# Adding the mirrored rows' even part on VectorE instead of GpSimd, with one tap behind each VectorE step

**Trace summary.** How to read it: one execution, slowest core, us unless ns; L and a number is a source line. 1 busy time by engine, 2 the same in 40 slices (tenths; PEclk the granted TensorE clock), 3 DMA queues, 4 the chain that set the end, 5 groups by cost and what they waited for, 6 DMA issues and landing times.

```text
span 3568.6 us, 45781 instructions
## 1 busy us (share of the span) xinstructions
PE 3199.1 (90%) x17184; PEld 2352.7 (66%) x17184; DVE 2837.0 (79%) x3465; ACT 1919.3 (54%) x3091; POOL 434.3 (12%) x264
## 2 busy tenths in 40 slices
PE   5599998989989899899999989899898998989979
PEld 4357586675866758576575766758667585775848
DVE  6779787797877888787797877978779787788843
ACT  4555746556464563655546465564655646456452
POOL 0002020020201203011020200202012030110202
PEclk9799999999999999999999999999999999999989
DMA  4347566565665665656466565666556666565566
GB/s 143 98 161 225 189 196 199 166 207 193 201 194 172 211 203 183 218 179 202 162 222 191 190 198 167 214 194 206 188 172 204 207 191 196 176 202 188 189 184 200
DMA packets 539354, 676.37 MB, mean 190 GB/s; under 512 B 46944, under 2 KB 440320, under 8 KB 539136
## 3 DMA queue, kind: packets, MB, share of 16 engines
q1 hardware_dynamic: 539136, 673.46, 59.4%
HBM read 404.90 MB, written 268.44 MB: 189 GB/s over the span
## 4 chain that ended last, share of the span: by engine, by line
DVE 48%; PE 36%; ACT 9%; issue 6%; DMA 1%; SPq 0%; DVEq 0%; ACTq 0%
DVE xr L974 28%; PE pslot L531 24%; DVE xs L1182 8%; PE pgram L694 3%; PE pslot L574 2%; DVE fxl L961 2%; PE pslot L612 2%; ACT fxh L750 2%; DVE fxl L1168 2%; ACT xr L763 2%; PE pslot L680 2%; DVE Z L1117 2%; DVE Z L1115 2%; ACT padded L755 2%; PE pslot L727 1%
## 5 line engine op out<-in xcount | busy, mean ns | idle before, releaser
L974 DVE SCALAR_TENSOR_TENSOR xr<-padded,dw_sb,xr 128x1024 f32<-128x1024 f32 x1024 | 1447.5, 1463 | 1.5
L516 POOL TENSOR_TENSOR xs<-xs,turned 128x512 f32<-128x512 f32 (+1 forms) x256 | 433.1, 1692 | 3125.3 <-ACT turned L838 3099.8
L837 ACT ACTIVATE turned<-pslot 128x504 f32<-128x504 f32 (+1 forms) x256 | 148.2, 579 | 695.1 <-PE pslot L531 695.1
L1182 DVE SCALAR_TENSOR_TENSOR xs<-pslot,po_b,xs 128x512 f32<-128x512 f32 x512 | 358.6, 740 | 161.0 <-PE pslot L531 161.0
L961 DVE TENSOR_TENSOR fxl<-xs,fxh 128x1024 fp32r<-128x1024 f32 x256 | 306.0, 1218 | 213.3 <-ACT fxh L750 213.2
L750 ACT ACTIVATE fxh<-xs 128x1024 fp32r<-128x1024 f32 x256 | 267.6, 1057 | 362.4 <-PE pslot L531 361.0
L531 PE MATMUL pslot<-fxh,wrh 128*128 128x512 f32 x1024 | 421.9, 412 | 39.8 <-DVE fxl L961 39.4
L531 PE MATMUL pslot<-fxh,pwh 128*128 128x512 f32 x1024 | 425.9, 416 | 0.0
L531 PE MATMUL pslot<-fxl,pwh 128*128 128x512 f32 x1024 | 414.7, 405 | 0.0
L531 PE MATMUL pslot<-fxh,pwl 128*128 128x512 f32 x1024 | 412.6, 403 | 0.0
L531 PE MATMUL pslot<-fxl,wrh 128*128 128x512 f32 x1024 | 407.8, 398 | 0.0
(11 more groups left out here) (104 smaller groups left out, 5042.6 us busy)
## 6 DMA issues: line engine op xcount, KB each, us to landing
xs<-in_x SPq DMA_DIRECT2D x128, 1024.0 KB, 5.9
xs<-in_x SPq DMA_DIRECT2D x480, 256.0 KB, 3.9
out_y<-xs SPq DMA_DIRECT2D x480, 256.0 KB, 2.8
rows_to_columns<-staged SPq DMA_DIRECT2D x256, 256.0 KB, 3.8
cols<-rows_to_columns SPq DMA_DIRECT2D x128, 512.0 KB, 3.5
columns_to_rows<-staged SPq DMA_DIRECT2D x128, 512.0 KB, 3.0
pix<-columns_to_rows SPq DMA_DIRECT2D x128, 512.0 KB, 4.8
xs<-in_x SPq DMA_DIRECT2D x32, 192.0 KB, 4.8
```

Of the source, the lines that this page charges most:

```text
L516: nc.gpsimd.tensor_tensor(own, own, turned[:, half, :, 0:S * n], ALU.add).then_inc(even_in[half][i % 2], 1)
L837: nc.scalar.activation(dst[:, :, 0:n, 1:S], src[:, :, 3:(3 - n if n < 4 else None):-1, S - 1:0:-1], ACT.Copy)
L974: nc.vector.scalar_tensor_tensor(out=conv_out(t, j), in0=conv_view(t, j, tap), scalar=dw_sb[:, t, tap:tap + 1], in1=conv_out(t, j), op0=AL ...
L1182: add = nc.vector.scalar_tensor_tensor(out=xs[:, i % 2, o, :], in0=pslot[:, k, CH * m:CH * (m + 1)], scalar=po_b[:, o:o + 1], in1=xs[:, i ...
```

**Old kernel.**

- median of the runs: 3568.39 us
- the profiled execution, its own time: 3570.74 us
- its span: 3568.6 us
- TensorE matmuls busy: 3199.1 us (90%)
- VectorE busy: 2837.0 us (79%)
- ScalarE busy: 1919.3 us (54%)
- GpSimd busy: 434.3 us (12%), of which 433.1 us the 256 additions of `turned` (1692 ns each)
- VectorE taps, 1024 of them: 1447.5 us, 1463 ns each
- chain that ended last: VectorE 48%, TensorE 36%, ScalarE 9%; the taps alone 28%

**Computes.**

```python
xr = einsum('bchw,oc->bohw', x, reduce_w) + reduce_b      # 512 -> 256 channels
xr = conv3x3_depthwise(xr, dw_w) + dw_b
xr = relu(batch_norm(xr))
fft_feat = fft2(xr, norm='ortho')
qkv = fft_feat.reshape(B, 8 heads, 32, H*W)
attn = softmax(((qn @ qn^T) * temperature).real)           # qn: qkv over its norm
out = ifft2(attn @ qkv.real, norm='ortho').real
g = sigmoid(gate_w2 @ relu(gate_w1 @ mean(xr)))
fwm = ifft2(fft_feat * fft2(g * xr)).real
y = einsum('bchw,oc->bohw', concat([out, fwm]), post_w) + post_b + x
```

**Change tried.** The 256 additions of `turned` go from GpSimd's list to VectorE's, at the units E0 and E1 of each chunk, as tensor_tensor of the same shape. The four semaphores for them become one. The taps of the output stage, of which one stood behind P0 and mostly three behind P1, now stand one behind each of E1, D4, P0 and P1 (none behind E1 of chunk 0 and D4 of chunks 0 and 1); there are 29 of them in the stage as before. `middle_rows`, the preparation of the next image's first rows, stays behind P1 of chunk 6, now ahead of the tap there.

```diff
-CONV_PER_POST = [1, 2] + [1, 3] * 6 + [1, 1]
+POST_TAPS = {"E1": 1, "D4": 1, "P0": 1, "P1": 1}
...
+def post_taps(u):
+
+    kind, i = u
+    return 0 if i == 0 and kind in ("E0", "E1") or kind == "D4" and i < 2 else POST_TAPS.get(kind, 0)
+
+
 def conv_before(p):
 
-    return min(sum(CONV_EARLY.values()) + sum(CONV_PER_POST[:p]), CONV_OPS * NCONV)
+    order = unit_order(True)
+    at = order.index((f"P{p % 2}", p // 2)) if p < 2 * NCH else len(order)
+    return min(sum(CONV_EARLY.values()) + sum(post_taps(u) for u in order[:at]), CONV_OPS * NCONV - ROW_TAPS)
...
 (GpSimd's list)
-            def batch(b):
-                for i in range(NCH):
-                    n = 3 if i == 0 else 4
-                    for half in range(2):
-                        own = xs[:, i % 2, 2 * half:2 * half + 2, CH // 2:CH // 2 + S * n]
-                        pool.wait_ge(res_full[half][i % 2], res_count(i, b))
-                        pool.wait_ge(even_out, 2 * i + half + 1 + 2 * NCH * b)
-                        nc.gpsimd.tensor_tensor(own, own, turned[:, half, :, 0:S * n],
-                                                ALU.add).then_inc(even_in[half][i % 2], 1)
...
 (ScalarE, E0 and E1)
-                                act.wait_ge(even_in[half][(i - 1) % 2], (i - 1) // 2 + 1 + NCH // 2 * b)
+                                act.wait_ge(even_in, 2 * i + half - 1 + 2 * NCH * b)
...
 (VectorE)
+                def conv_post(u):
+
+                    for _ in range(post_taps(u)):
+                        conv_step(early[0], conv_base, centre_base, below)
+                        early[0] += 1
+
+                def add_mirrored(i, half):
+
+                    n = 3 if i == 0 else 4
+                    dve.wait_ge(res_full[half][i % 2], res_count(i, b))
+                    dve.wait_ge(even_out, 2 * i + half + 1 + 2 * NCH * b)
+                    own = xs[:, i % 2, 2 * half:2 * half + 2, CH // 2:CH // 2 + S * n]
+                    nc.vector.tensor_tensor(own, own, turned[:, half, :, 0:S * n], ALU.add).then_inc(even_in, 1)
+
                 for u in (order_last if last else order):
                     kind, i = u
+                    if kind in ("E0", "E1"):
+                        add_mirrored(i, int(kind[1]))
+                        if not last:
+                            conv_post(u)
...
-                        dve.wait_ge(even_in[half][i % 2], i // 2 + 1 + NCH // 2 * b)
+                        dve.wait_ge(even_in, 2 * i + half + 1 + 2 * NCH * b)
...
-                        if not last:
-                            p = 2 * i + half
-                            for n in range(conv_before(p), conv_before(p + 1)):
-                                conv_step(n, conv_base, centre_base, below)
-                            if p == 2 * NCH - 3:
-                                middle_rows(b + 1)
+                        if not last and (kind, i) == ("P1", NCH - 2):
+                            middle_rows(b + 1)
+                    if not last:
+                        conv_post(u)
```

More of the change, by code:

```diff
@@ L297, in build @@
         even_out = sem("even_out")
-        even_in = [[sem(f"even_in{h}{k}") for k in range(2)] for h in range(2)]
+        even_in = sem("even_in")
         small = sem("small")
@@ L507, in _ @@
             nc.gpsimd.memset(ones[:], 1.0).then_inc(cleared, 1)
-            def batch(b):
-                for i in range(NCH):
-                    n = 3 if i == 0 else 4
-                    for half in range(2):
-                        own = xs[:, i % 2, 2 * half:2 * half + 2, CH // 2:CH // 2 + S * n]
-                        pool.wait_ge(res_full[half][i % 2], res_count(i, b))
-                        pool.wait_ge(even_out, 2 * i + half + 1 + 2 * NCH * b)
-                        nc.gpsimd.tensor_tensor(own, own, turned[:, half, :, 0:S * n],
-                                                ALU.add).then_inc(even_in[half][i % 2], 1)
-            for b in range(B):
-                batch(b)
         @block.tensor
@@ L1186, in batch @@
                         add.then_inc(emptied[k], 1)
-                        if not last:
-                            p = 2 * i + half
-                            for n in range(conv_before(p), conv_before(p + 1)):
-                                conv_step(n, conv_base, centre_base, below)
-                            if p == 2 * NCH - 3:
-                                middle_rows(b + 1)
+                        if not last and (kind, i) == ("P1", NCH - 2):
+                            middle_rows(b + 1)
+                    if not last:
+                        conv_post(u)
                 assert count[0] == SMALL_PER, count
-                assert last or early[0] == sum(CONV_EARLY.values())
+                assert last or early[0] == CONV_OPS * NCONV - ROW_TAPS, early
             for b in range(B - 1):
```

**Effect.** Slower: a run takes 0.62% more time than it did.

The kernel became slower: 3585.51 us (median of 8 runs, 3582.41 to 3588.88) against 3563.73 us before, measured beside it (8 runs, 3549.72 to 3573.65). The ratio is 1.0062, with a 95% interval of 1.0043 to 1.0081. The profiled execution has a span of 3580.5 us.

A forecast was written before the change was run, and what follows sets the result against it. VectorE was taken to bound the output stage, TensorE close behind. Six chunks lose about 2.9 us an image, the last returns 2 to 3; net 0.4, 6 us over 15 images: 3574 us, 8 in 10 between 3543 and 3608.

The forecast's parts named there:

- E1: Unit of each output-stage chunk where TensorE was said to wait only 0.28 us for VectorE's additions before the change.
- the likeliest outcome: Whole kernel: a time within 0.3% of the kernel before, chance 0.37; faster 0.29, slower 0.34.
- VectorE sets the pace before, with TensorE close behind: Output stage before: chunks every 10.80 us, VectorE never idle between; removing VectorE work alone gains at most about 0.3 us.
- The disturbance by GpSimd: Output stage: three taps last 5.73 us, one alone 1.19 us; about 2.1 us a chunk are lost while GpSimd adds.
- the price of two additions: Output stage, VectorE: two additions of some 0.68 us or a little less add about 1.3 us a chunk.
- The loop of 11.26 us: Output stage, VectorE: 4.95 us waiting, three steps of 1.31 and two taps of 1.19; about 2.9 us an image lost.
- What the last chunk gives back: Last chunk: three taps ahead of it shrink to one; VectorE some 3 us earlier, TensorE gets 2 to 3 us.
- The net: Output stage: loss over six chunks less the last chunk's return, about 0.4 us an image, 6 us over 15 images.

**Why the prediction was right in its mechanism and short in its sum.**

The prediction was 3574 us, with the likeliest outcome a time within 0.3% of the kernel before, and a range from 3543 to 3608 us. Measured were 3585.51 us, inside the range, but 0.6% slower than before (interval 0.43 to 0.81%): not the outcome that was called likeliest.

**The main cause** is where the taps (the multiply-adds of the next image's convolution) stand in VectorE's list, not that VectorE makes the additions of `turned`. Each chunk of the output stage is a loop. After VectorE's additions of P1, its next step that depends on others, the low half of D4 (`fxl`), can't start for 4.96 us, as E1 and D4 on TensorE and ScalarE's copy come first. All that stands behind the low half up to P1's additions adds to that. The change put a tap there that had stood in the waiting time. With that one tap moved back behind P1 the kernel took 3534.17 us, 51 us under the changed one, and a chunk went from 11.31 to 10.67 us. With the taps spread as in the change but GpSimd still adding, it took 3584.97 us and a chunk 11.32 us, as with the whole change.

Point by point:

- **VectorE sets the pace before, with TensorE close behind: right, but TensorE is closer.** The prediction let at most 0.3 us a chunk be gained. With VectorE adding and the taps where they stood, a chunk took 10.68 us against 10.80. The kernel before shows that limit itself: its last image has no taps, and six of its chunks took 10.67 to 10.68 us. Of the 2.06 us that the three taps got shorter (5.73 to 3.67), the additions take 1.2, 0.12 are gained, and the rest became waits, 0.38 us of them for TensorE ahead of P0 and P1. That kernel took 3534.06 us, 1.0% under the kernel before.
- **The disturbance by GpSimd (2.1 us a chunk) and the price of two additions (1.3 us): right.** The same three taps lost 2.06 us, and two additions take 1.29 us. The Trainium skill, "SBUF — State Buffer", section "Who interferes with whom", says that a VectorE instruction with two SBUF inputs contends with a GpSimd instruction that reads SBUF; these taps have two such inputs, and the trace agrees.
- **The loop of 11.26 us through the waiting time, D4's low half, two taps, P0 and P1: right.** It measured 11.31 us, and six chunks cost 3.18 us an image, where 2.9 were forecast.
- **What the last chunk gives back (some 3 us): this step failed.** The prediction counted one tap left ahead of P1, the one behind P1 of chunk 6, and overlooked the one behind E1 of chunk 7, 1.19 us. Four taps stood before P1's end in the last chunk and three still do; the two additions came on top. It fell from 12.28 to 10.14 us, 2.14 us. The net is thus 1.04 us an image, 15.6 us in all, and not 6 us.
- **The residual's transfer: missing from the sum.** VectorE meets this wait ahead of the additions 56 times, up to 2.0 us long and 55.4 us in all. It mostly falls into time that VectorE would idle anyway before D4's low half, and most chunks stayed at 11.31 us; nine took 11.4 to 12.1 us, one of 11.89 us behind a wait of 1.87 us. The six chunks took 67.86 us in the image that was added up; in all 15 images together they took 5 us more than 15 times that. In the kernel where GpSimd added with the taps spread alike, every image stayed between 67.80 and 67.86 us.
- **Everything outside the output stage: put at nothing, and it was not.** From the end of one image's output stage to the first P1 of the next, ten of 14 stretches in the kernel before took about 141.7 us at a granted TensorE clock of 0.92, and four about 137.8 us at 0.95. With the change they took 139.3 to 140.4 us at 0.94 to 0.95, and in the three other kernels 139.2 to 140.1 us at 0.95. Over an execution that gave back 9 us with the change and 16 us in the other three, also where GpSimd still added. The clock averaged over an execution was 0.942 to 0.952 in the kernel before, 0.954 to 0.956 with the change and 0.959 to 0.961 in the other three. Why the kernel before got less is not shown.

In the profiled executions the output stage costs 22.2 us (53.5 lost, 31.3 given back), and the rest, with 1.5 us at the start, gives back 10.3 us, which is the 11.9 us between the two spans. The measured medians differ by 22 us. That this is also what the output stage alone costs is luck: runs of the kernel before scatter over 24 us, and its 13 runs beside the experiments had a median 5 us higher.

**What to carry to other kernels.**

An engine that works through a list in order has slots of unequal worth: filler work is free in front of a step that must wait for others, and lengthens the loop behind that step. Here a tap of 1.19 us on the wrong side cost 0.64 us a chunk (11.31 against 10.67), and not its full length, because without it TensorE's own pace became the limit. So before filler is spread evenly, the loop should be added up from one release to the next (here 4.96 us of waiting, plus everything after it), and filler placed until the waiting time is full and no further. Moving work to a faster engine and rearranging its list should be measured apart, since here the first came with 1.0% less time (some 0.6% of it in the output stage, the rest with the higher granted clock outside it) and the second more than undid it. The Trainium skill, "GPSIMD Engine Reference", section "Engine selection", advises VectorE for elementwise additions as GpSimd is about twice as slow at them; here the same additions took 1692 ns on GpSimd and 673 ns on VectorE, 2.5 times, and the advice held once the list was right.

**What the runs showed of the hardware.**

The taps that lose time are those that start while an addition of GpSimd is running. In one chunk of the kernel before, additions ran from 1590.16 to 1591.87 us and from 1592.14 to 1594.10 us. The tap that started at 1589.46, ahead of both, took 1.28 us as ever. The next two started at 1590.66 and 1592.88 us and took 2.30 and 2.31 us: each ended 1.09 us after the addition beside it. Even a short copy is held: of the 16 copies of 128x128 at the head of `middle_rows`, the two that started while an addition was running took 1.31 us (one at 1637.30, with GpSimd's addition from 1636.21 to 1638.52), and the other 14 took 0.21 to 0.23 us, also the one that started 0.04 us ahead of an addition. In the changed kernel all 16 took 0.22 to 0.23 us. GpSimd's time depends on VectorE's list as well: its additions took 1692 ns on average in the kernel before and 1883 ns where the taps alone were spread. And the time that VectorE loses to them costs nothing where it would have waited anyway: in that same kernel two taps took 3.50 us, against 2.47 us without GpSimd's work, and D4's low half started 4.96 us after P1's end all the same.
